# Small down product of a mixture-of-experts layer in three products of rounded halves, with the load of x behind the last up product

**Trace summary.** One profiled execution on the slowest core, in us unless ns is written; L12 is line 12 of the kernel. 1 busy time (PEld: TensorE's weight loads), 2 busy tenths in 40 slices (PEclk: granted clock), 3 DMA queues, 4 the chain that ended last, 5 costly groups with the idle time before them and its releaser, 6 DMA issues.

```text
span 339.3 us, 6670 instructions
## 1 busy us (share of the span) xinstructions
PE 292.1 (86%) x1768; PEld 247.6 (73%) x1768; DVE 207.5 (61%) x683; ACT 141.0 (42%) x408; POOL 213.2 (63%) x293
## 2 busy tenths in 40 slices
PE   3999967889999999999999999999999999991000
PEld 1466635637888888999999999999999999980000
DVE  1467888746677676556556565565555655650895
ACT  0446546653444433344444444444444444440000
POOL 8006999074888887577777777777677777742000
PEclk9999997679999999999999999999999999998555
DMA  7998999331233424253333333333234333323998
GB/s 227 427 399 315 375 395 411 138 81 37 72 94 128 137 81 138 89 177 107 120 107 106 117 114 115 113 104 116 97 105 126 107 120 106 111 79 109 394 415 350
DMA packets 19378, 59.03 MB, mean 174 GB/s; under 512 B 4560, under 2 KB 7376, under 8 KB 19216
## 3 DMA queue, kind: packets, MB, share of 16 engines
q1 hardware_dynamic: 11040, 35.00, 27.2%
q0 software_dynamic: 7584, 23.31, 21.3%
q10 hardware_dynamic: 720, 0.30, 0.4%
HBM read 42.87 MB, written 15.73 MB: 173 GB/s over the span
## 4 chain that ended last, share of the span: by engine, by line
PE 82%; DVE 7%; DMA 6%; SPq 2%; issue 1%; ACT 0%; POOLq 0%; DVEq 0%; ACTq 0%
PE bank L1236 16%; PE bank L1252 12%; PE bank L1290 8%; PE bank L1292 8%; PE bank L1245 6%; PE bank L1212 5%; DMA y_back<-y_rows 4%; PE bank L1286 4%; PE bank L1079 3%; PE bank L1267 3%; PE bank L1067 3%; PE bank L1269 3%; PE bank L1087 2%; PE bank L1287 2%; SPq L413 2%; PE bank L1173 2%
## 5 line engine op out<-in xcount | busy, mean ns | idle before, releaser
L482 POOL DMA_INDIRECT y_rows<-y_sb,scatter_index x79 | 81.0, 1025 | 37.2 <-issue 20.6
L475 POOL DMA_INDIRECT h_tile<-h_rows,gather_table x79 | 77.3, 978 | 34.9 <-issue 18.0
L1236 PE MATMUL bank<-w_high,tileT_high 128*128 (+1 forms) x158 | 70.4, 446 | 0.0
L647 ACT ACTIVATE tileT_high<-tileT 128x256 fp32r<-128x256 f32 x79 | 32.9, 417 | 90.2 <-DVE tileT L999 90.2
L1252 PE MATMUL bank<-w_large_up,tileT 128*128 x252 | 61.6, 326 | 0.0
L991 DVE TENSOR_TENSOR tileT_low<-tileT,tileT_high 128x256 fp32r<-128x256 f32 x79 | 33.7, 426 | 37.7 <-ACT tileT_high L647 37.7
L1031 DVE COPY hiddenT<-bank 96x128 f32<-96x128 f32 (+1 forms) x79 | 24.8, 314 | 49.6 <-PE bank L1269 49.6
L1252 PEld LDWEIGHTS bank<-w_large_up,tileT 128*128 128x128 f32 x252 | 42.7, 189 | 3.5
L1236 PE MATMUL bank<-w_low,tileT_high 128*128 (+1 forms) x158 | 44.2, 280 | 0.0
L470 POOL TENSOR_SCALAR row_hot<-iota_half,slot_row,token_value 128x128 f16<-128x128 f16 x36 | 30.3, 858 | 21.0 <-DVE slot_row L857 21.0
L676 ACT ACTIVATE y_sb<-bank,h_tile 128x256 f32<-128x256 f32 x63 | 29.9, 475 | 25.0 <-PE bank L1292 25.0
(11 more groups left out here) (196 smaller groups left out, 514.5 us busy)
## 6 DMA issues: line engine op xcount, KB each, us to landing
y_back<-y_rows SPq DMA_DIRECT2D x16, 512.0 KB, 10.2
w_large_up<-large_up SPq DMA_DIRECT2D x8, 768.0 KB, 10.6
w_small_up<-small_up SPq DMA_DIRECT2D x1, 4096.0 KB, 15.7
w_large_down<-large_down SPq DMA_DIRECT2D x8, 512.0 KB, 11.9
h_rows<-h_sb SPq DMA_DIRECT2D x4, 640.0 KB, 6.7
xT<-x_blocks SPq DMA_DIRECT2D x4, 512.0 KB, 6.9
w_small_down<-small_down SPq DMA_DIRECT2D x8, 256.0 KB, 12.1
x_back<-x_rows SPq DMA_DIRECT2D x4, 512.0 KB, 4.1
```

The source lines that it names most:

```text
L475: pool.indirect_dma_start(h_tile[:, t % H_RING, :], None, h_dram[:, :], bass.IndirectOffsetOnAxis(gather_table[:, t:t + 1].bitcast(U32), 0))\
L482: pool.indirect_dma_start(y_dram[:, :], bass.IndirectOffsetOnAxis(scatter_index[:, j:j + 1].bitcast(U32), 0), y_sb[:, j, :], None).then_in ...
L647: nc.scalar.activation(tileT_high[:, t % 2, :, :], tileT[:, t % 2, :, :], ACT.Copy)\
L1236: last = pe.matmul(out, rows[:, j, part, :], rhs(w, part), start=t < MIXED and c == 0 and n == 0, stop=c == KC - 1 and n == len(small) - 1 ...
```

**Old kernel.**

| of the kernel before | |
|---|---|
| time, median of 3 runs | 341.5 us (341.42 to 342.47) |
| profiled execution: its time, its span | 341.22 us, 339.3 us |
| TensorE busy | 292.1 us, 86% of the span |
| VectorE, ScalarE, GpSimd busy | 207.5, 141.0, 213.2 us |
| chain that ended last | TensorE 82%, VectorE 7%, DMA 6% |
| window 140 to 300 us | TensorE busy 160 of 160 us, granted clock 1.00 |
| window 320 to 339 us | TensorE busy 0, DMA share 0.97, 391 GB/s |
| load of x, four pieces of 512 KB | 4.1 us from issue to landing (median) |

**Reference program.**

```python
def _moe(x2d, Wg, Wu, Wd, cw):
    g = jnp.einsum('th,ehi->eti', x2d, Wg)
    u = jnp.einsum('th,ehi->eti', x2d, Wu)
    a = jax.nn.silu(g) * u * cw.T[:, :, None]
    return jnp.einsum('eti,eih->th', a, Wd)
...
w, sel = _routing(x, gate_w)                       # softmax weights of the top 4
cw_large = jnp.zeros((T, 32), x.dtype).at[rows, sel].add(w)
cw_small = jnp.zeros((T, 16), x.dtype).at[rows, sel // 2].add(w)
large = _moe(x, Wg, Wu, Wd, cw_large)              # inner size 96
small = _moe(x, cWg, cWu, cWd, cw_small)           # inner size 128
return large + 0.05 * small                        # and the outer x is added
```

**Change tried.** The small down product is made of three float32r products: hidden-high by weights-high, hidden-high by weights-low, hidden-low by weights-high. ScalarE writes the scaled weights rounded, once for all 16 chunks; VectorE makes the weights' low halves, one chunk in each mixed tile, ahead of the tile that uses it. The copy of the small hidden values out of PSUM becomes two instructions: ScalarE rounds them and VectorE subtracts. The large hidden values have a semaphore of their own. The weights' high halves lie where x's copy lay, so x is loaded into the place of the up weights' high halves, after the last up product.

```diff
--- before.py
+++ after.py
@@ -100,7 +100,9 @@
             pass
         w_large_up = sb("w_large_up", [P, EXPERTS, KC, 2 * INTER])
         w_large_down = sb("w_large_down", [P, EXPERTS, D])
-        w_small_down = sb("w_small_down", [P, CHUNKS, D])
+        with nc.sbuf_tensor("w_small_down", [P, CHUNKS, D], F32) as w_small_down:
+            pass
+        w_down_low = sb("w_down_low", [P, CHUNKS, D], F32R)
 
 
 
@@ -166,7 +168,6 @@
             is_odd = sb_late("is_odd", [P, EXPERTS])
             empty = sb_late("empty", [P, TILES])
             square = sb_late("square", [P, 2, P])
-            silu_first = sb_late("silu_first", [P, 1])
             ones = sb_late("ones", [P, P], BF16)
             iota_ew = sb_late("iota_ew", [P, PARTS, TOP_K], F16)
             iota_rows = sb_late("iota_rows", [P, P, TOP_K], F16)
@@ -206,14 +207,17 @@
             past = sb_late("past", [P, PURE], F16)
             together = sb_late("together", [P, 1])
             rest_value = sb_late("rest_value", [P, 1])
+        with nc.sbuf_tensor("x_back", [P, BLOCKS * D], F32) as x_back:
+            pass
         w_high = sb("w_high", [P, CHUNKS, KC, 2 * CINTER], F32R)
 
         with nc.sbuf_tensor("xT", [P, GROUPS, KC, UNROLL * P], F32) as xT:
             pass
         with nc.sbuf_tensor("marks", [P, GROUPS, 2, KC * UNROLL * P], F16) as marks:
             pass
-        x_back = sb("x_back", [P, BLOCKS * D])
+        w_down_high = sb("w_down_high", [P, CHUNKS, D], F32R)
         part_index = sb("part_index", [P, 1])
+        silu_first = sb("silu_first", [P, 1])
         part_left = sb("part_left", [P, 1])
         identity = sb("identity", [P, P])
         reset_e = sb("reset_e", [P, UNROLL, EXPERTS])
@@ -241,7 +245,9 @@
         tileT_low = sb("tileT_low", [P, 2, KC, P], F32R)
         silu_g = sb("silu_g", [P, 2, MIX_HID])
         hidden = sb("hidden", [P, 2, MIX_HID])
-        hiddenT = sb("hiddenT", [P, 2, 3, P])
+        hiddenT = sb("hiddenT", [P, 2, 2, P])
+        hiddenT_high = sb("hiddenT_high", [P, 2, P], F32R)
+        hiddenT_low = sb("hiddenT_low", [P, 2, P], F32R)
 
         adapter_loaded = sem("adapter_loaded")
         w_a_loaded = sem("w_a_loaded")
@@ -323,6 +329,9 @@
         hidden_ready = sem("hidden_ready")
         hiddenT_ready = sem("hiddenT_ready")
         hiddenT_copied = sem("hiddenT_copied")
+        hiddenT_high_made = sem("hiddenT_high_made")
+        large_hiddenT_copied = sem("large_hiddenT_copied")
+        down_low_made = sem("down_low_made")
         down_ready = sem("down_ready")
         down_copied = sem("down_copied")
         index_copied = sem("index_copied")
@@ -398,8 +407,8 @@
                 store_h(g)
 
 
+            sp.wait_ge(up_ready, TILES)
             for n in range(PIECES):
-                sp.wait_ge(tileT_ready, (n + 2) * UNROLL)
                 sp.dma_start(x_back[:, n * RUN:(n + 1) * RUN], x_rows[:, n * RUN:(n + 1) * RUN])\
                     .then_inc(x_rows_loaded, 16)
 
@@ -630,7 +639,8 @@
             for c in range(HIGHS_FIRST):
                 make_high(c)
             act.wait_ge(small_down_loaded, 16 * WEIGHT_PARTS)
-            nc.scalar.activation(w_small_down[:, :, :], w_small_down[:, :, :], ACT.Copy, scale=SMALL_SCALE)\
+            act.wait_ge(table_ready, 1)
+            nc.scalar.activation(w_down_high[:, :, :], w_small_down[:, :, :], ACT.Copy, scale=SMALL_SCALE)\
                 .then_inc(small_down_scaled, 1)
             for c in range(HIGHS_FIRST, HIGHS_BEFORE):
                 make_high(c)
@@ -646,6 +656,12 @@
                 act.wait_ge(tileT_copied, t + 1)
                 nc.scalar.activation(tileT_high[:, t % 2, :, :], tileT[:, t % 2, :, :], ACT.Copy)\
                     .then_inc(high_made, 1)
+
+            def split_hidden_high(t):
+                larges = 2 if t < MIXED else 1
+                act.wait_ge(large_hiddenT_copied, t + 1)
+                nc.scalar.activation(hiddenT_high[:, t % 2, :], hidden_bank[:, larges * P:(larges + 1) * P], ACT.Copy)\
+                    .then_inc(hiddenT_high_made, 1)
 
             def silu(t):
                 j = t % 2
@@ -683,6 +699,7 @@
             for t in range(TILES):
                 if t >= MIXED:
                     expert = load_expert(t)
+                split_hidden_high(t)
                 if t + 2 < TILES:
                     split_high(t + 2)
                 if t + 1 < TILES:
@@ -983,6 +1000,12 @@
                 dve.tensor_tensor(w_low[:, c], w_small_up[:, c], w_high[:, c].bitcast(F32), ALU.subtract)\
                     .then_inc(low_by_vector, 1)
 
+            def make_down_low(c):
+
+                dve.wait_ge(small_down_scaled, 1)
+                dve.scalar_tensor_tensor(w_down_low[:, c], w_small_down[:, c], SMALL_SCALE, w_down_high[:, c].bitcast(F32),
+                                         ALU.mult, ALU.subtract).then_inc(down_low_made, 1)
+
             for c in range(LOWS_BEFORE):
                 make_low(c)
 
@@ -1029,24 +1052,35 @@
                     dve.wait_ge(down_ready, t - 1)
                 larges = 2 if t < MIXED else 1
                 dve.tensor_copy(hiddenT[0:INTER, j, 0:larges, :],
-                                hidden_bank[0:INTER, 0:larges * P].rearrange("p (n t) -> p n t", n=larges))
-                dve.tensor_copy(hiddenT[:, j, larges, :], hidden_bank[:, larges * P:(larges + 1) * P])\
-                    .then_inc(hiddenT_copied, 1)
+                                hidden_bank[0:INTER, 0:larges * P].rearrange("p (n t) -> p n t", n=larges))\
+                    .then_inc(large_hiddenT_copied, 1)
+
+            def split_hidden_low(t):
+                j = t % 2
+                larges = 2 if t < MIXED else 1
+                dve.wait_ge(hiddenT_high_made, t + 1)
+                dve.tensor_tensor(hiddenT_low[:, j, :], hidden_bank[:, larges * P:(larges + 1) * P],
+                                  hiddenT_high[:, j, :].bitcast(F32), ALU.subtract).then_inc(hiddenT_copied, 1)
 
             copy_tileT(0)
             split_low(0)
             copy_tileT(1)
             multiply(0)
             split_low(1)
+            make_down_low(0)
             for t in range(TILES):
                 copy_hiddenT(t)
                 if t + 2 < TILES:
                     copy_tileT(t + 2)
+                split_hidden_low(t)
+                if t + 2 < TILES:
                     split_low(t + 2)
                 if t + 1 < TILES:
                     multiply(t + 1)
                 if LOWS_BEFORE + t < CHUNKS:
                     make_low(LOWS_BEFORE + t)
+                if t + 1 < CHUNKS:
+                    make_down_low(t + 1)
 
 
             dve.wait_ge(x_rows_loaded, 16 * PIECES)
@@ -1273,7 +1307,6 @@
             def down(t, expert):
                 e, chunk = expert
                 j = t % 2
-                pe.wait_ge(hiddenT_copied, t + 1)
                 if t >= 2:
 
                     pe.wait_ge(down_copied, t - 1)
@@ -1281,17 +1314,25 @@
 
                     pe.wait_ge(small_down_scaled, 1)
                 y = down_bank[j][:, 0:D]
+                pe.wait_ge(large_hiddenT_copied, t + 1)
                 if t < MIXED:
                     for n in range(2):
-                        pe.matmul(y, hiddenT[0:INTER, j, n, :], w_large_down[0:INTER, 2 * t + n, :], start=n == 0, stop=False)
-                    pe.matmul(y, hiddenT[:, j, 2, :], w_small_down[:, t, :], start=False, stop=True)\
-                        .then_inc(down_ready, 1)
-                    return
-                pe.matmul(y, hiddenT[0:INTER, j, 0, :],
-                          w_large_down[0:INTER, bass.ds(e, 1), :].rearrange("p o d -> p (o d)"), start=True, stop=False)
-                pe.matmul(y, hiddenT[:, j, 1, :],
-                          w_small_down[:, bass.ds(chunk, 1), :].rearrange("p o d -> p (o d)"),
-                          start=False, stop=True).then_inc(down_ready, 1)
+                        pe.matmul(y, hiddenT[0:INTER, j, n, :], w_large_down[0:INTER, 2 * t + n, :], start=n == 0, stop=False,
+                                  skip_group_check=True)
+                else:
+                    pe.matmul(y, hiddenT[0:INTER, j, 0, :],
+                              w_large_down[0:INTER, bass.ds(e, 1), :].rearrange("p o d -> p (o d)"), start=True, stop=False,
+                              skip_group_check=True)
+                pe.wait_ge(hiddenT_high_made, t + 1)
+                if t < MIXED:
+                    pe.wait_ge(down_low_made, t + 1)
+                for n, (rows, w) in enumerate([(hiddenT_high, w_down_high), (hiddenT_high, w_down_low),
+                                               (hiddenT_low, w_down_high)]):
+                    if rows is hiddenT_low:
+                        pe.wait_ge(hiddenT_copied, t + 1)
+                    part = w[:, t, :] if t < MIXED else w[:, bass.ds(chunk, 1), :].rearrange("p o d -> p (o d)")
+                    last = pe.matmul(y, rows[:, j, :], part, start=False, stop=n == 2, skip_group_check=True)
```

(1 more changed line is left out.)

**Outcome.** Run time went down by 0.77%.

| | before | after |
|---|---|---|
| time, median | 341.88 us (341.42 to 342.47, 4 runs) | 338.95 us (338.5 to 339.43, 4 runs) |
| profiled execution: its time, its span | 341.22 us, 339.3 us | 338.89 us, 337.0 us |
| TensorE, VectorE busy | 292.1, 207.5 us | 286.6, 221.4 us |
| ScalarE, GpSimd busy | 141.0, 213.2 us | 166.0, 212.3 us |

The ratio of after to before is 0.9923 (95% interval 0.9897 to 0.9949): faster, by 2.9 us between the medians, about half of the 5.5 us that were forecast.

A forecast was written before the change was run, and what follows sets the result against it. The prediction took TensorE, never idle in the tile stage, as the bound, with GpSimd close behind. Its sum was 341.5 - 6.3 (tiles) + 1.0 (load of x) - 0.2 (last down product) = 336.0 us, between 333.5 and 339.0.

The forecast's parts named there:

- Each tile saves about 0.08 us: Tile stage, TensorE: three float32r products take 0.35 us where one float32 product took 0.43, saving about 0.08 us a tile.
- 6.3 us over all tiles: Tile stage: 5.0 us saved over the 63 pure tiles and 1.3 us over the 16 mixed ones.
- about 0.09 us of slack a tile: GpSimd's gather and scatter, 2.65 us a tile with gaps: a pure tile can hardly shrink by more than about 0.09 us.
- the added hop from VectorE to ScalarE and back: Tile stage: the large product of 0.44 us comes first and covers the hop, with some 0.4 us to spare.
- 1.0 us for the load of x at the end: Kernel's end: x's load takes 5.4 us, fits narrowly in 7 us, shares DMA engines with the last scatters; costs 1.0 us.
- The strongest opposing way: Kernel's end: 5.4 us of x wholly before the read-back, last scatters 2 us later, only 5 us saved; ends at 343.9 us.
- the slower outcome: Whole kernel: the changed kernel is slower than the kernel before; chance 0.10.
- The last down product gives back 0.2 us: Kernel's end: the last down product, shorter and begun sooner, saves 0.2 us.

**Why the time fell, and by only half of the forecast.**

The main cause of the gain is the small down product: three float32r products hold TensorE for 0.35 us where one float32 product held it for 0.43, in a stage where TensorE is never idle. A pure tile went from 2.66 to 2.58 us and a mixed one from 3.84 to 3.77, and the last up products start 5.34 us earlier. With x not loaded at all, the changed kernel took 335.97 us, less than the kernel before (340.79 us on the same chip) by 4.8 us between the medians and by 6.0 by the ratio (0.9824); that is about the gain of the product without the cost of the move. Its tiles were no faster for the missing load: the last up products of its profiled execution start at 298.27 us, against 297.84 with it. The Trainium skill's page "FP8 and Floating Point Precision" (section "TensorE Precision Notes") says that true float32 takes four passes through the array, all products of high and low halves. The trace agrees in size: a float32 product of 256 columns takes 0.43 us and a float32r product 0.12 us, 3.7 times less, and the three products of the change are those four without low by low.

The main cause of the shortfall is the move of x. Loaded behind the last up product, its 2.1 MB are in the DMA engines together with the last scatter, whose landing went from 2.4 to 5.25 us after its issue; the read-back of the tiles' results waits for that landing. With the move alone in the kernel before, the landing was 4.87 us and the time higher by 2.9 us between the medians, 2.4 by the ratio; with the changed kernel's load left out or begun after the landing it was 2.41 us again.

Point by point:

- "Each tile saves about 0.08 us": right, both in the pure and in the mixed tiles.
- "6.3 us over all tiles": too much by about 1 us, the trace shows 5.34. Most tiles keep the 2.58 us, but ten of sixty pure ones took 2.61 to 2.86 us, at the same granted clock of 1.00; the mean pure tile was 2.593. In all four kernels with the three products there were such tiles, in both kernels with the float32 product none (2.660 each). In the longest one TensorE's next weight load starts 0.22 us late, and the trace shows no other engine that it waits for; what stops it there was not settled.
- That GpSimd had about 0.09 us of slack a tile and would allow the gain was right as far as the gaps show it: the longer one fell by 0.07 us, to within 0.02 of the shorter. That the added hop from VectorE to ScalarE and back is covered by the large product was right too: in the tile stage TensorE is not seen to wait for it.
- "1.0 us for the load of x at the end" is the step that failed. It held the load against the length of the gap (5.4 us of data in 7 us) and put 1.0 us, without a working, on the engines that x shares with the last scatters. Neither half held. The load took 8.8 us from its first issue to its last data. The scatter's data began 3.5 us after its issue instead of 1.55 and moved more slowly, so its landing was put off until x was through: 2.87 us, nearly three times the term. The strongest opposing way in the forecast named it ("the last scatters land 2 us later"), but the slower outcome had a chance of 0.10. That way also let x lie wholly in front of the read-back, which it did not.
- "The last down product gives back 0.2 us": 0.16. From the first read-back issue to the end another 0.33 us were added, for which the forecast had no term; no run isolates them.

Together -5.34 - 0.16 + 2.87 + 0.33 = -2.3 us in the two profiled spans, against the -5.5 us forecast; by the medians it is -2.9 us.

**What to carry to other kernels.**

A transfer that is moved into a gap is not free because its bytes fit there: look at who waits for the completion of small transfers in the same gap, and count the time until the bulk data queued ahead are through, at the rate that this stretch gives and not at that of a busier one. Here the load was cheap where its data were finished before the last waited-for transfer reached the engines (half of x put that landing off by 0.1 us), and dear where it overlapped (2.9 us). And where one engine is never idle, the gain per step read from its rows held (0.08 us a tile), but the sum over the steps came out at 5.3 of 6.3 us: look at every step, not at one, before multiplying.

**What the runs showed of the hardware.**

A scatter of 128 KB, issued while 2.1 MB of x were in the same DMA engines, landed 5.25 us after its issue, and 2.41 us after it with the load left out. Its data were late, and not only the notice of their end. They began 3.5 us after the issue instead of 1.55, which is 1.9 of the 2.87 us lost, and took 1.4 us instead of 0.5 until the last record. For 1.9 us before, from 302.62 to 304.55, x's queue moved 0.77 MB and the scatters' queue nothing, though another scatter had been issued at 300.43.

The Trainium skill's page "DMA: Bandwidth & Descriptors" (section "Queues, rings and completion order") says that each engine takes turns between the queues that have work for it, and that the increment of a semaphore lands only after every earlier write of that engine, also of other queues. The trace shows such turns from 304.55 to 305.95, where 0.12 MB of a scatter move beside 0.41 MB of x, but not in the 1.9 us before; whether the scatter's work stood ready then is not shown. The second rule is not needed for the 5.25 us, as the data themselves came late, and no run here tests it.
